# The last two stages by halves of the tokens, interleaved, and the direct term as a matrix product

## The diff under test

The four engines' streams after attention are now written out in `TAIL_PE`, `TAIL_ACT`, `TAIL_DVE` and `TAIL_POOL`. f1 of both MLPs works on 256 tokens at a time (16 steps instead of 8, each with half the columns), and the second half of layer 2's MLP, the state space layer and the last MLP are interleaved by halves. The copies out of the turned banks are divided: ACT takes bank 0, DVE takes bank 1 at the same time. The f2, direct and s5 results of token tile t all go to PSUM bank 3 + t. The direct term is computed on TensorE: POOL builds two diagonal 128x128 matrices once, and `last direct` multiplies the turned, scaled and shifted input by them into the bank that `s5` then accumulates on. The table of Gelu is loaded early by one activation of one column.

```
-    ("f1", 5), ..., ("f2", 6), ("s5p", 0), ("s5p", 1),
+    ("f1", 5), ..., ("f2", 6), ("s5p", 0),
...
+TURN2_BANKS, F1_BANKS, TOKEN_BANK = (0, 7), (1, 2), 3
...
-                            gp.tensor_tensor(skip_cols[:, 0:KD, :], gate_d, scale3, ALU.mult)
-                            gp.tensor_tensor(skip_cols[:, KD:2 * KD, :], gate_d, shift3, ALU.mult).then_inc(bb_ready, 1)
+                            gp.tensor_scalar(skip_diagonal[:, 0, :], ident[:], gate_d[:, 0, :], None, ALU.mult)
+                            gp.tensor_scalar(skip_diagonal[:, 1, :], ident[:], gate_d[:, 1, :], None, ALU.mult).then_inc(bb_ready, 1)
...
+TAIL_PE = (
+    some("proj", 0, 1, 2, 3) + some("turn2", 0, 1) + some("f1", 0, 1) + some("turn2", 2) + some("f1", 2) + some("turn2", 3) + some("f1", 3, 4, 5, 6, 7)
+    + quarters("f2", 0, 1) + some("f1", 8, 9) + some("last turn", 0) + some("f1", 10, 11) + some("last turn", 1) + some("f1", 12, 13)
+    + some("last bu", 0) + some("last direct", 0) + some("f1", 14, 15) + quarters("f2", 2) + some("last s5", 0) + quarters("f2", 3)
+    + some("last turn2", 0, 1) + some("last f1", 0) + some("last turn", 2, 3) + some("last f1", 1, 2, 3) + some("last bu", 1) + some("last direct", 1)
+    + some("last f1", 4, 5, 6, 7) + quarters("last f2", 0) + some("last s5", 1) + quarters("last f2", 1) + some("last turn2", 2, 3)
+    + some("last f1", *range(8, 16)) + quarters("last f2", 2, 3))
+TAIL_ACT = (
+    some("table", 0) + some("turn2", 0) + some("f1", 0, 1) + some("turn2", 1) + some("f1", *range(2, 12)) + some("last turn", 0)
+    + some("f1", 12, 13, 14, 15) + some("last table", 0) + some("last turn2", 0) + some("last f1", 0, 1) + some("last turn", 1)
+    + some("last f1", *range(2, 8)) + some("last turn2", 1) + some("last f1", *range(8, 16)))
+TAIL_DVE = (
+    some("mix", *range(T + 1)) + some("turn2", 0) + some("mix", T + 1) + some("turn2", 1)
+    + some("end", 0) + some("last count", 0) + some("last apply", 0) + some("end", 1) + some("last count", 1) + some("last apply", 1)
+    + some("last turn", 0) + some("last rotate", 0) + some("last back", 0) + some("end", 2) + some("last count", 2) + some("last add", 0)
+    + some("last apply", 2) + some("last mix", 0) + some("last turn2", 0) + some("end", 3) + some("last count", 3) + some("last apply", 3)
+    + some("last turn", 1) + some("last rotate", 1) + some("last back", 1) + some("last add", 1) + some("last mix", 1) + some("last turn2", 1)
+    + some("last f2", 0, 1, 2, 3))
+TAIL_POOL = (
+    some("mix", 0) + some("last half", 0) + some("last root", 0, 1, 2) + some("last root2", 0, 1) + some("last root", 3) + some("last base", 0, 1)
+    + some("last root2", 2, 3) + some("last base", 2, 3))
...
+    def f1_place(n):
+        return slice(n // KF * HALF, (n // KF + 1) * HALF), psum[:, F1_BANKS[n % 2], 0:HALF]
...
+                dve.tensor_scalar(turned_over[:, 1, at], psum[:, TURN2_BANKS[1], at], scale2[:, 1, e:e + 1], shift2[:, 1, e:e + 1],
+                                  ALU.mult, ALU.add).then_inc(hT_ready_v.sem, 1)
...
-                pool.tensor_tensor(sk[:, n, :], xn[:, n, :], skip[:, 0, :], ALU.mult).then_inc(skip_step.sem, 1)
-                pool.tensor_tensor(sk[:, n, :], sk[:, n, :], skip[:, 1, :], ALU.add).then_inc(skip_step.sem, 1)
-                pool.tensor_tensor(x_tile(e, n), x_tile(e, n), sk[:, n, :], ALU.add).then_inc(skip_ready.sem, 1)
...
+            elif stage == "direct":
+                for t in (2 * n, 2 * n + 1):
+                    for k in range(KD):
+                        pe.matmul(psum[:, TOKEN_BANK + t, tok(k)], xT[:, k, tok(t)], diagonal[:, k, :], start=(k == 0), stop=False)
...
-                    pe.matmul(psum[:, LAST_S5_BANKS[t], 0:D], xs[:, tok(t)], w_out, start=True, stop=True).then_inc(s5_ready.sem, 1)
+                    pe.matmul(psum[:, TOKEN_BANK + t, 0:D], xs[:, tok(t)], w_out, start=False, stop=True).then_inc(s5_ready.sem, 1)
```

More of the change, by code:

```diff
@@ L764, in apply, with step @@
         dve.tensor_scalar(self.dst[:, t, :], self.x_tile(0, t), self.moments[:, t, 0:1], self.root_[:, t:t + 1], ALU.subtract, ALU.mult).then_inc(self.done.sem, 1)
[L766 to L785, removed]
+    def step(self, dve, t, end, add):
+        if t < end:
+            add(t)
+        if 0 < t <= end:
+            self.count(dve, t - 1)
+        if t < end:
+            self.take(dve, t)
+        if 0 < t <= end:
+            self.lift(dve, t - 1)
+        if t >= 2:
+            self.apply(dve, t - 2)
 def once(order):
@@ L1312, in _ @@
                     elif stage == "s5p":
[L1313 to L1323, removed]
+                        pe.wait_ge(bb_ready, 1)
+                        for k in range(KD):
+                            last = turn(nc, psum[:, 2, tok(k)], bb[:, tok(k)], ident[:])
+                        last.then_inc(bb_turned, 1)
                     elif stage == "turn":
@@ L1728, in attention_order @@
         yield from items
[L1729 to L1732, removed]
-    for t in range(T):
-        for q in range(4):
-            yield "f2", 4 * t + q, 0
-            if t == T - 1 and q == 0:
-                yield "last bu", 0, 0
-            elif t and q == 2:
-                yield "last turn", t - 1, 0
-        if t == T - 1:
-            yield "last rotate", 0, 0
-        yield "end", t, 0
-        yield "last skip", t, 0
@@ L1752, with some, quarters @@
-HALF = L // 2
+def some(stage, *numbers):
+    return [(stage, n, 0) for n in numbers]
+def quarters(stage, *tiles):
+    return [(stage, 4 * t + q, 0) for t in tiles for q in range(4)]
+TAIL_PE = (
[5 more added lines that the diff above has]
+    + some("last f1", *range(8, 16)) + quarters("last f2", 2, 3))
@@ L1790, in attention @@
     scale1, shift1, scale2, shift2 = (mods[:, i, :, :] for i in range(4))
-    half, mx, rd = small(1), small(T, HEADS), small(T, HGROUP)
+    half, mx, rd, warm = small(1), small(T, HEADS), small(T, HGROUP), small(1)
     identb = front["identb"]
@@ L2265, in act @@
         for stage, n, e in items:
[L2266 removed]
+            if stage == "table":
+                act.wait_ge(half_ready, 1)
+                act.activation(warm, half, ACT.Gelu_apprx_tanh)
+            elif stage in ("turn", "turn2"):
                 read, dst, scale, shift, ready = (
                     (turned, xT, scale1, shift1, xT_ready) if stage == "turn" else (turned2, hT, scale2, shift2, hT_ready))
[L2270 to L2274 removed]
+                act.wait_ge(read.sem, read.at(e, 2 * n + 2))
+                act.activation(dst[:, 0, half_at(n)], psum[:, TURN2_BANKS[0], half_at(n)], ACT.Identity, scale=scale[:, 0, e:e + 1],
+                               bias=shift[:, 0, e:e + 1]).then_inc(ready.sem, 1)
             elif stage == "f1":
+                at, place = f1_place(n)
                 act.wait_ge(f1_ready.sem, f1_ready.at(e, n + 1))
@@ L2340, in dve @@
             elif stage == "add":
-                norm_second.tiles(dve, s5_sum)
+                for t in (2 * n, 2 * n + 1):
+                    s5_sum(t)
+                    norm_second.take(dve, t)
+                for t in (2 * n, 2 * n + 1):
+                    norm_second.count(dve, t)
+                    norm_second.lift(dve, t)
+            elif stage == "mix":
+                for t in (2 * n, 2 * n + 1):
+                    norm_second.apply(dve, t)
             elif stage == "f2":
```

207 lines of the change are left out of this document (105 added, 102 removed).

## What the kernel has to compute

```
# layer 2, after attention
xn = layer_norm(x, g, b) * (1 + scale_mlp) + shift_mlp
x  = x + gate_mlp * (gelu(xn @ W1) @ W2)                 # 256 -> 1024 -> 256
# layer 3
y_mod = _ln(y) * (1 + scale_a) + shift_a
Bu = y_mod @ B_bar.T                                     # 64 complex states
xs = scan(x_t = Lam_bar * x_{t-1} + Bu_t)                # along the tokens
a_y = 2 * real(xs @ C.T) + D_diag * y_mod                # the direct term: D_diag * y_mod
y = y + gate_a * a_y
y_norm = _ln(y) * (1 + scale_c) + shift_c; y_mod = y_norm * (1 + scale_ff) + shift_ff
return y + gate_ff * (gelu_tanh(y_mod @ W1 + b1) @ W2 + b2)
```

## The kernel as it stood

| what | value |
|---|---|
| median of the runs | 483.64 us (2 runs, 481.7 and 485.58) |
| the profiled execution's own time | 475.02 us |
| its span on the slowest core (core 7) | 473.2 us |
| spans of the 8 cores | 464.3 to 473.2 us |
| PE busy | 313.2 us (66%) |
| DVE busy | 251.3 us (53%) |
| ACT busy | 184.4 us (39%) |
| POOL busy | 125.0 us (26%) |
| last projection of attention starts | 380.48 us |

### Profiler output for the unedited kernel

One profiled execution on the slowest core, in us unless ns is written; L12 is line 12 of the kernel. 1 busy time (PEld: TensorE's weight loads), 2 busy tenths in 40 slices (PEclk: granted clock), 3 DMA queues, 4 the chain that ended last, 5 costly groups with the idle time before them and its releaser, 6 DMA issues. The chain is left out here.

```text
span 473.2 us, 4532 instructions; the slowest of 8 cores (464.3 to 473.2 us)
## 1 busy us (share of the span) xinstructions
PE 313.2 (66%) x1413; PEld 179.6 (38%) x1413; DVE 251.3 (53%) x642; ACT 184.4 (39%) x310; POOL 125.0 (26%) x225
## 2 busy tenths in 40 slices
PE   1134388770257362669899617589999759965897
PEld 0133243440233120547358306412232244653366
DVE  2556276663946768754005298699992040168001
ACT  1737667453052245432320104702678633110420
POOL 1001020007025116776885691000000020252200
PEclk9999999565595568797799776855999998996799
DMA  7999929009761000080000340000000000000001
GB/s 197 327 345 339 318 82 286 10 4 86 155 228 36 1 12 0 1 265 6 2 1 0 74 161 0 1 0 2 2 1 3 0 1 0 1 1 0 0 0 44
DMA packets 21033, 35.39 MB, mean 75 GB/s; under 512 B 5049, under 2 KB 16766, under 8 KB 20754
## 3 DMA queue, kind: packets, MB, share of 16 engines
q1 hardware_dynamic: 20866, 35.09, 25.9%
q10 hardware_dynamic: 144, 0.03, 0.0%
HBM read 34.53 MB, written 0.54 MB: 74 GB/s over the span
## 5 line engine op out<-in xcount | busy, mean ns | idle before, releaser
L1916 ACT ACTIVATE l_prob<-k_psum 128x512 f32<-128x512 f32 x64 | 34.6, 602 | 31.1 <-PE k_psum L1964 31.1
L2069 DVE TENSOR_REDUCE l_small<-k_psum 128x1 f32<-128x512 f32 x64 | 41.2, 680 | 3.4 <-PE k_psum L2046 3.3
L760 POOL TENSOR_TENSOR l_small<-l_small 128x1 f32<-128x1 f32 x12 | 6.9, 581 | 134.3 <-DVE l_small L756 134.3
L2046 PE MATMUL k_psum<-l_kT,l_qT 96*128 96x512 bf16 x64 | 30.9, 505 | 1.7 <-DVE l_kT L1901 1.3
L97 PE MATMUL k_psum<-k_ident,k_arena_a 128*128 128x128 bf16 (+1 forms) x58 | 6.9, 284 | 31.4 <-DVE k_arena_a L1538 23.0
L1964 PE MATMUL k_psum<-l_qT,l_kT 99*128 99x512 bf16 x64 | 24.0, 405 | 1.4 <-ACT l_prob L1916 1.0
L315 ACT ACTIVATE k_arena_c<-su_raw 128x1536 bf16<-128x1536 f32 x12 | 17.8, 1484 | 14.5 <-DMA su_raw<-in_L_cond_wa 14.3
L354 PE MATMUL k_psum<-su_asum,su_ones 128*128 128x1 f32 x14 | 4.1, 360 | 28.5 <-DVE su_asum L470 28.5
L97 PE MATMUL k_psum<-l_identb,l_part 128*96 128x128 bf16 x128 | 10.6, 258 | 17.5 <-DVE l_part L2138 16.6
L298 POOL TENSOR_TENSOR su_rms<-su_ms,su_half 1x1 f32<-1x1 f32 x6 | 5.8, 960 | 57.9 <-DVE su_ms L512 57.9
L324 ACT ACTIVATE su_raw<-su_raw,su_back 128x1536 bf16<-128x1536 f32 x10 | 15.3, 1570 | 8.3 <-DVE su_raw L485 8.3
(11 more groups left out here) (387 smaller groups left out, 794.5 us busy)
## 6 DMA issues: line engine op xcount, KB each, us to landing
su_raw<-in_L_cond_wa SPq DMA_DIRECT2D x6, 1536.0 KB, 30.3
k_arena_b<-in_L_cond_wm SPq DMA_DIRECT2D x1, 2048.0 KB, 10.3
l_w_f<-in_L_cond_ffn_w SPq DMA_DIRECT2D x2, 1024.0 KB, 11.5
k_arena_a<-in_L_cond_W SPq DMA_DIRECT2D x2, 1024.0 KB, 8.4
k_arena_b<-in_L_cond_W SPq DMA_DIRECT2D x2, 1024.0 KB, 8.8
su_raw_small<-in_L_cond_wa SPq DMA_DIRECT2D x1, 1792.0 KB, 10.9
su_raw_small<-in_L_cond_wa SPq DMA_DIRECT2D x1, 1536.0 KB, 17.9
k_arena_b<-in_L_cond_ada_W SPq DMA_DIRECT2D x1, 1536.0 KB, 21.9
```

Of the source, the lines that this page charges most:

```text
L760: pool.tensor_tensor(self.root_[:, t:t + 1], self.variance[:, t:t + 1], self.half, ALU.pow).then_inc(self.rooted.sem, 1)
L1916: act.activation(prob[:, s % 2, j, :], psum[:, st_bank(n), :], ACT.Exp, scale=float(HD) ** -0.5).then_inc(exp_ready.sem, 1)
L2046: pe.matmul(psum[:, s_bank(n), :], qT[e % 2][0:SROWS, n // T, tok(n % T)], kT[e % 2][0:SROWS, n // T, :], start=True, stop=True).then_inc( ...
L2069: dve.tensor_reduce(mx[:, n % T, n // T:n // T + 1], psum[:, s_bank(n), :], AX.X, ALU.max).then_inc(max_ready.sem, 1)
```

## Expected

PE's waits for DVE's chains and the half-speed clock bound the tail. 387.2 + 66.1 + 3.05 + 2.0 = 458.35 for the last product, 12.3 sooner, plus 1.05 from layer 1: 13.3 off 483.64, about 470 us, range 461 to 477.

## On the chip

Run time went down by 3.6%.

The changed kernel takes 467.39 us (median of 11 runs, 457.5 to 485.39), the kernel before on the same chip 485.94 (10 runs, 477.03 to 492.52). The ratio is 0.9641 with a 95% interval of 0.9551 to 0.973. In some executions the cores of one die run at a lower granted clock and end some per cent later; ratios leave such disturbed runs out, and of the changed kernel's 11 only five are free of it (median 462.21). A second set gave 0.9642 (0.9586 to 0.9698). The profiled execution took 458.97 us where the one before took 475.02; its slowest core is core 1 with a span of 457.2 us.

The account below looks back on a forecast made before the run.

Parts of the forecast that it names:

- Layer 1: Layer 1's MLP: four products and DVE's two copies go, so the barrier comes 1.05 us sooner (bounds 0 and 1.10).
- f1 starts early: Layer 2's f1 needs only turned tiles 0 and 1, so it starts at 387.2 instead of 389.24 us.
- PE's work: From f1's start to the last product: f1, f2, transposes, bu, s5 and direct term sum to 66.1 us on PE.
- ACT keeps up: Half steps of f1: a Gelu round takes 0.64 to 0.73 us, under the step's 0.875; cost taken as 0.
- The pauses: PE's remaining waits in the tail: 0.65 + 0.65 + 1.1 + 0.65 = 3.05 us.
- The relief from POOL: Direct term leaves POOL, so DVE's back operations take 0.42 instead of 0.76 us; s5 slack 1.95, or about 0.4 with disturbed durations.
- Clock: Tail on the slowest core: one stretch at half clock, costing 2.0 us (bounds 0 and 6.0).
- at most one: Sign of being right in the changed profile: at most one slow stretch of the clock.
- The rival of the low clock at every join: Three slow starts at the joins cost 6.0 us instead of 2.0: gain 9.3, 474.3 us; chance 0.12.
- Chains not covered: PE stands through DVE's whole chain in each half, 28.8 us instead of 3.05: 496 us; chance 0.04.
- half steps bound by ACT: Gelu rounds of f1's half steps 0.07 us too long per step: gain 11.1, 472.5 us; chance 0.09.
- the last MLP's table: Rival: ACT reloads its table at each change between Gelu and scaled copy, six at 1.28, 7.7 us; chance 0.02.

Follow-up runs that it names:

- pool_direct: Changed kernel with the direct term as three POOL operations per tile instead of products on PE, in the new order; undisturbed tail 72.12 us, one timing 462.31 us.
- changed_again: The changed kernel once more, unedited, on the same chip as a variant with more work ahead of each join; ratio 0.9642 to the kernel before.
- warm_start: Changed kernel with more work ahead of joins and an earlier first-half copy, plus twelve unread products in six PE waits up to f1; 457.35 us, ratio 0.9564 to before.

## Afterwards

### Why the prediction was right, and where its terms were off

The forecast was 470.0 us from 483.64, 13.3 sooner (2.8%); measured are 467.39 and a ratio of 0.9641, 3.6% or 17.4 us of 483.64. Direction, mechanism and range held. The size was low by 4 us. The sum of the prediction gives a tail of 77.87 (458.35 less 380.48), 12.3 under the 90.16 of before. On an undisturbed core it went from 90.1 to 73.9, 16.3; the average core gained 15.0. With 0.96 from layer 1 that is 17.2 and 16.0 us.

- **Layer 1.** 1.05 predicted, 0.96 measured (7.60 to 6.64 from turn to barrier), 0.89 when put back. Held; the profile before already had the next group start 0.93 behind the four products (258.22), not 1.05. POOL's two operations of 0.60 each delayed nothing, as costed.
- **f1 starts early.** 6.7 after the projection, measured 6.77 on the four undisturbed cores. On the other four, the slowest among them, the projections themselves met the slow clock, and f1 came at 8.15 to 8.32.
- **PE's work.** 66.1 predicted; 67.12 from f1 to the end on an undisturbed core, less 2.57 of waits, is 64.55. This sum was too high by 1.55. Transposes with other work behind them follow at 0.22 per tile (402.23 to 402.44, where the next f1 step begins); the 0.44 of the earlier trace rows is the length shown for a pair, which runs on past the start of what follows. All ten tiles took 3.2 instead of 4.4. The direct term: 0.89 per half instead of 1.1 (-0.42), since the 1.10 of the earlier trace rows is such a length too. Passes of 256 columns: 0.216 instead of 0.2184 (-0.7). What is left over, +0.8, lies in part in groups behind a wait, which are slower (four passes in 0.94 and not 0.863 at 419.16), and is not measured item by item.
- **ACT keeps up.** Gelus of 256 columns take 0.39 and 0.48 at a distance of 0.863. Held. (The 0.07 that the prediction reads between PE's end and the last Gelu is 0.03 by the earlier trace rows: 389.24 + 15.70 against 404.97. It changes nothing.)
- **The pauses.** 3.05 predicted at four places, 2.57 at three: 0.69 instead of 0.65, 1.20 instead of 1.1, 0.68 instead of 0.65, and none at the turn of `hn` 0, where 0.65 was predicted: its apply had begun at 417.06, and only within the four turns (0.95 from 417.53) lie some 0.3 for `hn` 1 that no bracket shows. The waits at the turns of `xn` 0 to 2, at both bu and at both s5 were zero, and rotate with back took 4.25 and 4.33. Held, but for that one.
- **The relief from POOL.** The prediction left s5 a slack of 1.95, or about 0.4 with the disturbed durations; measured are 1.62 (operands written at 411.44, s5 at 413.06). pool_direct kept 0.42 per operation with POOL at work, since POOL no longer stands beside `back`. That the direct term's columns on PE are a net loss of 1.8 us in the new order, the prediction did not say.
- **Clock: the term that missed most.** 2.0 was taken for one slow stretch on the slowest core, and "at most one" was a sign of being right. Four of eight cores had none, one had one of 1.4. Core 1, the slowest, had two: 1.5 in the projections, where the prediction looked for none, and 1.6 behind f1, 3.2 together. It is also the term that varies: in changed_again a core lost 6.1.

The rival of the low clock at every join came closest to that core: 6.0 predicted, three stretches. The rule of the Trainium skill (TensorE: Matmul & The Clock Gate, "HAM oscillation — how this bites in real kernels"), that bursts with waits between them can each start at half rate, is borne out by warm_start in its converse: with the waits filled, no stretch of the tail is slow. As a forecast for every core it would have been wrong here: four of eight had no slow stretch. Chains not covered and half steps bound by ACT did not occur, and the last MLP's table was loaded once, at 410.21 (1.28 us), while ACT had nothing to do until 418.51.

Why four us more than forecast: on an undisturbed core 1.55 of work, 0.5 of pauses and 2.0 of clock, less 0.1 at layer 1. These are sizes of terms, not a missing mechanism. On core 1 the clock took 3.2, and its tail of 77.06 is only 0.8 below the sum; it gained 13.1 on core 7's tail before. The profiled execution gained 16.05 (475.02 to 458.97) because core 1 also reached the projections 2.95 sooner than core 7 had, 0.96 of it by layer 1. The other 2.0 is which core comes late, which the prediction did not model. And 467.39 stands so near to 470 in part by luck, since six of its 11 runs are disturbed ones.

### What to carry to other kernels

Where PE waits for a chain on DVE, halve the tokens and put the other half's products ahead of each wait; count the pauses that remain and then fill those too (3.5 to 3.7 us of tail more here). Before moving work to TensorE to relieve another engine, ask who sets the end in the new order: by then POOL did the direct term for 0.02 us, PE for 1.78. When costing a group of products that has others behind it, take the distance between starts, not the length shown for a short group, which runs on past the start of the next.

### What the runs showed of the hardware that was not expected

- The same stream of waits left the clock at 1.00 on one core and cost another 6.1 us in the same execution (3.72 against 6.76 us for the same 16 passes). The Trainium skill (TensorE: Matmul & The Clock Gate, "What's actually happening") says that the count of slow products at a start varies from run to run; here it varied between two cores within one execution. With twelve unread products of 128x128 in the waits, no core of the profiled execution had it.
- A copy of 256 columns out of PSUM with scale and bias took 0.54 on DVE and 0.57 on ACT, not the 0.42 that a two-operand addition of that size takes; f1 was 0.05 later than predicted.
- Two engines at the copies, each on its own bank, were worth only 0.29 us in the new order, because the copy on DVE delays the next tile there.
- DVE's applies beside a POOL operation took 1.23 us a pair instead of 0.92 (pool_direct, 422.90).
